# A two-layer graph network on one core: late loads, stage ends in another order, and shared work in the last stage

**Profile.** The page is one execution under the profiler, slowest core; times in us unless marked ns, Lnnn a source line. Parts: engine busy times, 40 slices in busy tenths (PEclk is TensorE's granted clock), DMA queues, the critical chain, the costliest instruction groups (busy, mean ns, idle before and its releaser), DMA issues. The chain is left out here.

```text
span 2132.4 us, 32605 instructions
## 1 busy us (share of the span) xinstructions
PE 1802.1 (85%) x9434; PEld 1382.7 (65%) x9434; DVE 1728.2 (81%) x4114; ACT 1279.2 (60%) x2267; POOL 1403.5 (66%) x1457
## 2 busy tenths in 40 slices
PE   6999988989999994999999969998999986555554
PEld 4788867877777773555555557777777775444443
DVE  7999977887888884899999967666776677888887
ACT  3666647877888783233233324444444447999998
POOL 6777747777777775777777637777777773333333
PEclk9999989999999997999999989999999997555555
DMA  4777768888787774566656547666665655999998
GB/s 130 223 223 224 223 213 252 265 257 244 246 238 236 240 233 149 184 194 203 189 179 207 176 144 238 216 209 209 191 208 186 202 168 183 417 409 409 406 414 326
DMA packets 191516, 504.49 MB, mean 237 GB/s; under 512 B 40080, under 2 KB 64686, under 8 KB 191384
## 3 DMA queue, kind: packets, MB, share of 16 engines
q1 hardware_dynamic: 81548, 226.25, 33.9%
q10 hardware_dynamic: 53388, 189.26, 22.2%
q0 software_dynamic: 56448, 87.51, 15.1%
HBM read 381.11 MB, written 188.48 MB: 267 GB/s over the span
## 5 line engine op out<-in xcount | busy, mean ns | idle before, releaser
L489 POOL DMA_INDIRECT ag<-agg_rows,ptr x392 | 392.7, 1002 | 151.2 <-issue 117.4
L489 POOL DMA_INDIRECT mg<-max_rows,ptr x392 | 393.1, 1003 | 141.6 <-issue 113.8
L928 PE MATMUL p_ps_a<-w_dst,p_xt_sb 128*128 128x256 f32 x1568 | 366.0, 388 | 15.2 <-ACT p_xt_sb L957 14.1
L1350 PE MATMUL q_ps_h<-q_xt,w_h 128*128 128x512 f32 x1176 | 325.0, 412 | 50.1 <-DVE an L1427 50.0
L928 PEld LDWEIGHTS p_ps_a<-w_dst,p_xt_sb 128*128 128x128 f32 x1568 | 295.4, 193 | 69.8 <-issue 17.1
L523 PE MATMUL ps_y<-ident,th 128*128 128x128 f32 (+1 forms) x784 | 190.2, 424 | 150.2 <-ACT th L1518 148.6
L1350 PEld LDWEIGHTS q_ps_h<-q_xt,w_h 128*128 128x128 f32 x1176 | 209.2, 191 | 100.4 <-issue 63.8
L523 PEld LDWEIGHTS ps_y<-ident,th 128*128 128x128 f32 (+1 forms) x784 | 152.0, 221 | 188.1 <-ACT th L1518 187.9
L489 POOL DMA_INDIRECT b_xs_sb<-x,src_cols x196 | 203.1, 1036 | 69.6 <-issue 52.2
L489 POOL DMA_INDIRECT xs<-in_x,src_cols x196 | 199.2, 1016 | 70.6 <-issue 58.1
L1427 DVE TENSOR_SCALAR an<-ag,norm_node 128x256 f32<-128x256 f32 x392 | 120.2, 368 | 135.5 <-DMA ag<-agg_rows,ptr 135.4
(11 more groups left out here) (154 smaller groups left out, 3695.0 us busy)
## 6 DMA issues: line engine op xcount, KB each, us to landing
x_ring<-x SPq DMA_DIRECT2D x191, 512.0 KB, 7.6
p_x<-in_x SPq DMA_DIRECT2D x97, 512.0 KB, 4.8
x<-yo ACTq DMA_DIRECT2D x97, 512.0 KB
out<-r_yo ACTq DMA_DIRECT2D x97, 512.0 KB, 6.7
h_t<-hs ACTq DMA_DIRECT2D x66, 512.0 KB, 3.0
hs<-h_t SPq DMA_DIRECT2D x66, 512.0 KB, 9.2
max_rows<-rows ACTq DMA_DIRECT2D x49, 512.0 KB, 3.4
agg_rows<-b_rows_sb ACTq DMA_DIRECT2D x49, 512.0 KB, 5.2
```

The source lines that it names most:

```text
L489: nc.gpsimd.indirect_dma_start(out=dest[:, w.slot(4), j, :], out_offset=None, in_=table, in_offset=bass.IndirectOffsetOnAxis(ap=cols[:, w. ...
L928: mm = nc.tensor.matmul(ps_a[0:n, w.slot(2), j, :], xt[:, w.slot(2), c, j * P:j * P + n], w_dst[:, c, :], start=(c == 0), stop=(c == C - 1))
L1350: nc.tensor.matmul(part(ps_h[:, s, :, :], m, n), w_h[kw][:, c, m * P:(m + 1) * P], part(xt[kx][:, s, :, :], c, n), start=(k + c == 0), sto ...
```

**Timings so far.**

| what | before |
|---|---|
| median of 3 runs (lowest to highest), us | 2138.93 (2134.51 to 2139.01) |
| the profiled execution, us | 2134.58 |
| its span, us | 2132.4 |
| busy share of the span: PE, DVE, ACT, POOL | 85%, 81%, 60%, 66% |
| DMA: bytes, mean rate | 504.49 MB, 237 GB/s |
| bytes per second in the last six of 40 equal slices of the span, GB/s | 417 409 409 406 414 326 |
| TensorE's granted clock in the same slices, tenths of full speed | 5 5 5 5 5 5 |
| last stage, x1 loads: count, KB, median us from issue to landing (with those of the projection) | 191, 512.0, 7.6 |
| last stage, h loads | 66, 512.0, 9.2 |
| last stage, stores of out | 97, 512.0, 6.7 |

**Task.**

```python
deg = maximum(segment_sum(ones, dst), 1);  norm = deg ** -0.5
# layer 0: maximum over the edges that end in a node
e   = relu((x[dst] - x[src]) @ theta_w.T + theta_b + x[src] @ phi_w.T + phi_b)
x   = layernorm(x + where_finite(segment_max(e, dst), 0))
# layer 1: sum over edges, a loop message, batch norm, tanh
msg = ccorr(x[src], edge_attr) @ w_in          # circular correlation
h   = segment_sum(msg, dst) * norm + w_bias + ccorr(x, loop_rel) @ w_loop
h   = (h - mean(h, 0)) * rsqrt(var(h, 0) + 1e-5) * bn_gamma + bn_beta
out = layernorm(x + tanh(h))
```

**Patch.** The weights of the later stages are loaded by SyncE in the maxima stage and no longer at the end of the stage before. At the end of the maxima stage the last tiles' steps come in another order, and VectorE scales half the rows of the last tile. In the edge stage the second and third edge loads wait for the first transposes. In the projection the gathered sums are scaled in place, four slots instead of two copies, and their slot is free once TensorE has read it. Eight more tiles of h than every fourth are kept instead of five. In the last stage tanh is written over h, one row of four goes from ScalarE to GpSimd, and the last tile's steps come earlier. The wait for h's slot is now for TensorE's transposes. (Left out: a list of unsorted edges, not taken here; a table scratch reused; steps that only split a function by tile.)

```diff
-                for dest, w in ((wl, w_loop), (wi, w_in), (idft_sb, idft_t)):
-                    sp.dma_start(dest[:, :, :], chunks(w)).then_inc(loaded_w, 16)
-
-                for c in range(C):
-                    win = bass.AP(loop_rel2.tensor, c * P, [[1, P], [1, D]])
-                    sp.dma_start(hankel[:, c, :], win).then_inc(loaded_w, 16)
-                sp.dma_start(dft_sb[:, :, :], dft).then_inc(loaded_w, 16)
-                sp.dma_start(sig[:, :], sigma).then_inc(loaded_w, 16)
-                for dest, v in ((wb_col, w_bias), (gam_col, bn_gamma), (bet_col, bn_beta)):
-                    load_column(sp, dest, v, loaded_w)
...
+                for dest, w in ((wl, w_loop), (wi, w_in), (idft_sb, idft_t)):
+                    sp.dma_start(dest[:, :, :], chunks(w)).then_inc(loaded_w, 16)
+
+                for c in range(C):
...
-                    for j in range(J):
+                    for j in range(J // 2 if w.last else J):
...
+                def root_late(w):
+                    if not w.last:
+                        root(w)
+
+                def root_last(w):
+                    if w.last:
+                        root(w)
+
+                unrolled(NT, [(0, clear), (2, copy_spectrum), (2, copy_xt), (5, root_late), (7, store_x1),
+                              (6, normalise), (5, root_last)])
...
+                def normalise_half(w):
+                    if not w.last:
+                        return
+                    s = w.slot(2)
+                    dve.wait_ge(p_nb, w.t + 1)
+                    need(dve, p_st[w.slot(4)], w.t // 4 * 16)
+                    for j in range(J // 2, J):
+                        a = v.tensor_scalar(out=yo[0:TP, w.slot(4), j, :], in0=res[0:TP, w.slot(4), j, :],
+                                            scalar1=rs[0:TP, s, j:j + 1], scalar2=nb[0:TP, s, j:j + 1],
+                                            op0=ALU.mult, op1=ALU.add)
+                    a.then_inc(p_nb, 1)
...
+                unrolled(NT, [(1, add_max), (2, variance_late), (1, relu_add), (3, scales_late), (2, scales_second),
+                              (1, statistics), (0, fold_edges), (1, variance_soon), (2, scales_third),
+                              (1, scales_last), (1, normalise_half)])
...
+                        if w.t in (1, 2):
+                            sp.wait_ge(b_xt, w.t)
...
-        MORE = tuple(range(9, NT - 4, 20))
+        MORE = tuple(range(9, NT - 4, 12))
...
-                    need(pool, q_nrm, w.t - 3)
+                    need(pool, q_h, (w.t - 3) * C)
...
-                                                  an[0:n, s, j, m * P:(m + 1) * P], ident[0:n, 0:n],
+                                                  ag[0:n, w.slot(4), j, m * P:(m + 1) * P], ident[0:n, 0:n],
...
-                    need(dve, q_h, (w.t - 1) * C)
                     for j in range(J):
-                        a = v.tensor_scalar(out=an[0:n, w.slot(2), j, :], in0=ag[0:n, w.slot(4), j, :],
+                        a = v.tensor_scalar(out=ag[0:n, w.slot(4), j, :], in0=ag[0:n, w.slot(4), j, :],
...
-            th = sb("th", [P, 2, C, TILE], at=mem)
...
-                        sp.wait_ge(r_th, w.t - 3)
+                        sp.wait_ge(r_bk, w.t - 3)
...
-                    need(act, r_bk, w.t - 1)
                     for m in range(C):
-                        a = nc.scalar.activation(part(th[:, w.slot(2), :, :], m, n), part(source, m, n),
+                        a = nc.scalar.activation(part(source, m, n), part(source, m, n),
                                                  ACT.Tanh, bias=bn_shift[:, m:m + 1], scale=bn_scale[:, m:m + 1])
...
-                    for j in range(J):
+                    for j in range(J // 2 if w.last else J - 1):
...
+                    act.wait_ge(r_yp, w.t + 1)
+                    if w.last:
+                        act.wait_ge(r_nb, NT + 1)
...
-                        mm = transpose_back(th[:, w.slot(2), :, :], ps_y[:, w.slot(2), :, :], c, n)
+                        mm = transpose_back(h_tile(tile_of(w)), ps_y[:, w.slot(2), :, :], c, n)
...
+                def normalise_half(w):
+                    if not w.last:
+                        return
+                    dve.wait_ge(r_nb, w.t + 1)
+                    need(dve, r_st[w.slot(4)], w.t // 4 * 16)
+                    for j in range(J // 2, J - 1):
+                        a = v.tensor_scalar(out=yo[:, w.slot(4), j, :], in0=res[:, w.slot(4), j, :],
+                                            scalar1=rs[:, w.slot(2), j:j + 1], scalar2=nb[:, w.slot(2), j:j + 1],
+                                            op0=ALU.mult, op1=ALU.add)
+                    a.then_inc(r_nb, 1)
...
+                unrolled(NT, [(1, add), (3, shift), (2, statistics_late), (2, variance_late), (1, statistics_last),
+                              (1, variance_last), (3, normalise_half)])
...
-                unrolled(NT, [(0, rsqrt)])
+                def normalise_last(w):
+                    n = TP if w.t == 0 else P
+                    s, j = w.slot(2), J - 1
+                    slot_free(pool, r_st, w)
+                    pool.wait_ge(r_nb, w.t + 1)
+                    nc.gpsimd.tensor_scalar(out=yo[0:n, w.slot(4), j, :], in0=res[0:n, w.slot(4), j, :],
+                                            scalar1=rs[0:n, s, j:j + 1], scalar2=nb[0:n, s, j:j + 1],
+                                            op0=ALU.mult, op1=ALU.add).then_inc(r_yp, 1)
+
+                unrolled(NT, [(0, rsqrt), (1, normalise_last)])
```

More of the change, by code:

```diff
@@ L140, in gnn_kernel @@
         ptr = sb("ptr", [P, NQ], I32)
-        has_edges = sb("has_edges", [P, NQ])
         norm_node = sb("norm_node", [P, NQ])
@@ L354, in gnn_kernel @@
         o_moved = sem("o_moved")
-        o_near = sem("o_near")
         o_lists = sem("o_lists")
@@ L372, in _ @@
                     flat = [t.rearrange("n o -> (n o)") for t in sorted_lists]
-                    sp.dma_start(d_now[:, :], flat[1][1:1 + EP].rearrange("(r c) -> r c", c=D)).then_inc(o_near, 16)
-                    sp.dma_start(d_before[1:ER, :], flat[1][D:EP].rearrange("(r c) -> r c", c=D)).then_inc(o_near, 16)
-                    sp.dma_start(d_before[0:1, 1:D], flat[1][1:D].rearrange("(r c) -> r c", r=1)).then_inc(o_near, 16)
+                    sp.dma_start(d_now[:, :], flat[1][1:1 + EP].rearrange("(r c) -> r c", c=D)).then_inc(o_lists, 16)
+                    sp.dma_start(d_before[1:ER, :], flat[1][D:EP].rearrange("(r c) -> r c", c=D)).then_inc(o_lists, 16)
+                    sp.dma_start(d_before[0:1, 1:D], flat[1][1:D].rearrange("(r c) -> r c", r=1)).then_inc(o_lists, 16)
                     for n in range(3):
@@ L469, in _ @@
                                     op0=ALU.add).then_inc(o_rank, 1)
-                    dve.wait_ge(o_lists, 3 * 16)
+                    dve.wait_ge(o_lists, 6 * 16)
                     v.tensor_copy(out=floats[:, :, :, :], in_=ints[:, :, :, :]).then_inc(o_t, 1)
-                    dve.wait_ge(o_near, 3 * 16)
                     dve.wait_ge(masks_stored, 2 * 16)
@@ L894, in load_x @@
                     sp.dma_start(p1_x[0:n, w.slot(4), :, :], node_rows(x, w.t, w.last)).then_inc(p_x[w.slot(4)], 16)
+                for dest, w in ((wl, w_loop), (wi, w_in), (idft_sb, idft_t)):
+                    sp.dma_start(dest[:, :, :], chunks(w)).then_inc(loaded_w, 16)
+                for c in range(C):
+                    win = bass.AP(loop_rel2.tensor, c * P, [[1, P], [1, D]])
+                    sp.dma_start(hankel[:, c, :], win).then_inc(loaded_w, 16)
+                sp.dma_start(dft_sb[:, :, :], dft).then_inc(loaded_w, 16)
+                sp.dma_start(sig[:, :], sigma).then_inc(loaded_w, 16)
+                for dest, v in ((wb_col, w_bias), (gam_col, bn_gamma), (bet_col, bn_beta)):
+                    load_column(sp, dest, v, loaded_w)
                 with sp.If(sp.value_load(unsorted[0:1, 0:1]) > 0):
@@ L986, in store_x1 @@
                     act.wait_ge(p_y, w.t + 1)
+                    if w.last:
+                        act.wait_ge(p_nb, NT + 1)
                     act.dma_start(node_rows(x1, w.t, w.last), yo[0:n, w.slot(4), :, :]).then_inc(p_st[w.slot(4)], 16)
-                unrolled(NT, [(0, clear), (2, copy_spectrum), (2, copy_xt), (5, root), (6, normalise), (7, store_x1)])
+                def root_late(w):
[6 more added lines that the diff above has]
+                              (6, normalise), (5, root_last)])
                 all_stored(act, p_st, NT)
@@ L1041, in scales, with variance_late, variance_soon, scales_late @@
                                            in1=rs[0:n, w.slot(2), :], op0=ALU.mult, op1=ALU.mult).then_inc(p_nb, 1)
-                unrolled(NT, [(1, add_max), (2, variance), (1, relu_add), (3, scales), (1, statistics),
-                              (0, fold_edges)])
+                def normalise_half(w):
[9 more added lines that the diff above has]
+                    a.then_inc(p_nb, 1)
```

(52 more changed lines are left out.)

**Outcome.** The edit hardly moved the run time (-0.43%).

The changed kernel took 2129.82 us (2127.17 to 2133.98, 5 runs) beside 2138.93 us for the kernel before: a ratio of 0.9957 with a 95% interval of 0.9945 to 0.9969, 9 us less. The profiled execution took 2127.17 us, its span is 2125.3 us.

The account below looks back on a forecast made before the run. The last stage was taken as bound by ScalarE and transfers together, under 420 GB/s. Fewer transfers (4 us), higher rate (4), the last tile's end (3) and the maxima stage's end (2) gave 13 us less: 2126 us, range 2110 to 2137.

Parts of the forecast that it names:

- a ceiling of 420 GB/s: Last stage: the transfer rate, flat at 416 to 420 GB/s in most slices, was read as topping out at 420.
- fewer transfers: Last stage: three more kept tiles remove 3 of some 258 transfers, 1.2%, about 4 us less.
- a higher rate: Last stage: with ScalarE no longer in step, DMA rises from 410 to perhaps 415 GB/s, about 4 us less.
- the row taken from ScalarE: Last stage: one row of four removes about 0.59 us per tile, more than 50 us over 98 tiles, mostly lost.
- The reordered end: End of the last stage: statistics one step earlier and a shared scaling take some 3 us off.
- The maxima stage's end: End of the maxima stage: the same kind of tail as the kernel's end, an estimated 2 us less.
- The weight loads: Moved to the maxima stage: they shift work without a visible price, so no gain was counted.
- The projection: Projection: TensorE busy 437 of 490 us; scaling in place keeps a slot longer, four slots leave room, nothing counted.
- the way to a slower kernel: Last stage: GpSimd's row and VectorE slow each other, 0.5 us more per tile on VectorE, 2146 us; slower 0.08.
- VectorE's 3.05 us a tile: Last stage: VectorE's time per tile, set against the 3.43 us period.
- the fast one: Last stage: 420 GB/s is no ceiling, and VectorE's pace gives about 2105 us.

**Why the total was met and most of its steps were not.**

The main cause of the 9 us: the weight loads no longer stand ahead of the last stores of the first stage (3.6 us), and the second and third edge loads no longer run beside the first gathers of the edge stage (2.8 us in the mean, with a larger scatter); the new order at the maxima stage's end adds about 2 us. The kernel before with these three parts alone took 2129.07 us against 2136.56 us for the kernel before beside it, ratio 0.9955, the whole change 0.9957. The changed kernel without the first two took 2136.66 us against 2137.24 us, so hardly anything of the gain is left.

The prediction was 2126 us: 11 of 13 us from the last stage and 2 from the maxima stage's end. Measured were about 9 from ahead of the projection and none from the last stage. The total fits by luck, because two errors cancel.

- The last stage was priced as held by a ceiling of 420 GB/s, with 4 us for fewer transfers and 4 us for a higher rate. This is the step that failed. The stage kept its length (348.7 us, then 349.9) and the rate fell from 410 to 402 GB/s. What held it was a loop: VectorE's shift (minus the mean times the reciprocal root) waits for GpSimd's power (that root, 1.01 us) and comes ahead of the next tile's statistics in VectorE's list, so a tile took 3.44 us though ScalarE had less to do and fewer bytes passed. With that one step moved behind the statistics the median tile fell to 3.1 us, the last stage to 341.1 us and the kernel to 2118.55 us; only then did the loads hold ScalarE up much, for 32.1 of 238 us, at up to 421 GB/s. Some 4 us of these 8.8 us are the long tiles told of below, since the changed kernel without them has a last stage of 345.8 us. The ceiling was read at the right height, but it is the second limit and not the first.
- The loop could be seen before. In the page's chain of what ended last GpSimd's power is the largest line (5%, about 98 times 1.01 us); and at the end of the timeline, where no load is left and ScalarE idles, VectorE's shifts still come 3.43 us apart (2120.11, 2123.54). A period that outlasts the engines and transfers said to set it belongs to something else. 1.405 MB a tile at 410 GB/s also gives 3.43 us: a rate measured in a held stage gives back the stage's own pace.
- That most of the row taken from ScalarE would be lost: right, for the wrong reason. ScalarE was busy 214.64 us of 250 instead of 245.22 and the tile stayed. The Trainium skill's Perfetto Trace Analysis (section Identifying the Most-Contended Engine) says to optimize the engine with the highest occupancy first (for transfers it goes by HBM utilization). Here the trace does not agree: ScalarE stood at 98%, and freeing it left the last stage as long. In the kernel before, moving the shift behind the statistics gained nothing either (2137.35 us), as ScalarE needs 3.40 us a tile there; loop, ScalarE and transfers stood within some 2% of each other (3.44, 3.40 and, as a mean of the changed kernel once the loads held its stage, 3.38 us).
- The reordered end was to take 3 us off: it took 2.6 us from last add to last store. The maxima stage's end was to give 2 us: from its last gather to the first of the edge stage it was 15.7 to 16.7 us in the old order and 13.6 to 14.1 us in the new one, so about 2.
- The weight loads were counted at nothing, as work that is only shifted: wrong by 3.6 us. With them ahead, the first stage's last store landed 6.0 us after its issue and the next stage's first gather came 7.1 us after it; with the weights loaded later these were 2.9 and 4.0 us. The wait of the edge loads was not counted at all: with it the first transpose comes 7.3 us after the first gather and without it 10.9 us.
- The projection was to change nothing: 526.3 and 526.2 us. On the way to a slower kernel GpSimd's row and VectorE were to slow each other by 0.5 us a tile: VectorE's add, twice a tile, went from 668 to 677 ns in the mean, the statistics stayed at 413 ns. VectorE's 3.05 us a tile, on which that way and the fast one rest, is 3.01 us by its own rows (219.69 of 250 us at 3.43 us a tile); nothing here turns on it.

Part of the late gain was made and lost again. The changed kernel with the three early parts undone took 2132.48 us against 2136.56 us, yet all parts together gain no more than the early ones. In the changed kernel every eighth tile of the last stage is 0.35 us longer, 12 times; with three fills of 0.06 us more ahead of VectorE's loop they vanished, and the kernel took 2124.38 us, ratio 0.9936. Without the long tiles the halves add up within the noise: 0.0045 off for the early parts, 0.0021 for the late ones, 0.0064 for both with the fills.

**What to carry to other kernels.**

Before pricing a change by the busiest engine or the fullest DMA, look for a step that waits for another engine in every tile, however short the wait (here 0.22 us), and follow it round: if it closes on itself, the sum round the loop is the period, and relief anywhere else is worth nothing until that loop is opened. A wait of this kind goes behind work that doesn't need it. At stage borders look at what is queued ahead of the last store and the first gather: moving bulk loads back by some 6 to 14 us paid more here than 31 us of relief on an engine.

**What was not expected of the hardware.**

- VectorE paused 0.27 us without a visible cause, every 27.9 us, with 128 of its records in the trace (waits on semaphores included) from one pause to the next. Ahead of the statistics, on the loop, each pause cost 0.35 us; moved by three instructions it cost nothing that the trace shows. The Trainium skill's Runtime: NRT & Kernel Launch (section Instruction fetch mechanics) says that instructions are refilled in blocks of 256 and that crossing a border is mostly hidden. The fixed places and their shift are of that kind, but the trace has 128 records here and not 256, and whether a pause is hidden depends on where in the loop it falls. That these pauses are such refills, no run here shows.
- A DMA share of 1.02 stood at 402, 406 and 411 GB/s alike, and at 402 GB/s in a stage that the loop of VectorE and GpSimd held and not the transfers.
